# Causal mask as extra rows of the score operands, maxima turned in the other bank, and a half unit of hidden moved ahead of h

### What does this kernel compute?

```python
def attention(x, Wq, bq, Wk, bk, Wv, bv, Wo, bo):      # cut
    ...
    logits = jnp.einsum('bhqd,bhkd->bhqk', q, k) / jnp.sqrt(jnp.float32(D))
    causal = jnp.triu(jnp.ones((Tt, Tt), dtype=bool), 1)
    logits = jnp.where(causal, -jnp.inf, logits)
    attn = jax.nn.softmax(logits, axis=-1)
    ...

x = x + recurrence(layernorm(x))
x = x + ffn(layernorm(x))         # silu(x @ up) * (x @ gate) @ down, ternary weights
x = x + attention(layernorm(x))
x = x + ffn(layernorm(x))
```

### Which lines change?

The causal mask of the second 128 queries is no longer a product of its own. The stacks get 26 more rows, written once, whose product adds a large negative power of two to later keys; the scores of these queries then read 125 rows instead of 96. The three rows of the maxima lie in between, so they are zeroed in the query stack by one more transfer for each batch. The maxima are turned in `ffn_side` in the loop, where TensorE no longer waits for x1 ahead of it, but waits for ScalarE's copy before it transposes norm 1 into the same bank. VectorE does the second unit's first half of `hidden` ahead of `normalise(1, ...)`, and GpSimd waits for that norm before `hidden_low(1, b - 1, 0)`.

```diff
@@ -34,6 +34,13 @@
     NG = H // HG
     SLOT = HG * T + HG * P
     CR = 6 * HD
+    MB, MHIGH, MLOW = 5, 23, 2
+    NM = -(-P // MB)
+    CX, CM = CR + 3, CR + 3 + NM
+    K_POW = [MHIGH - 60 + p * (MHIGH + MLOW) for p in range(MB)]
+    Q_POW = [MHIGH - p for p in K_POW]
     LN_EPS, Q_EPS = 1e-5, 1e-8
     UP = 2.0 ** 11
     KHID = 0.25 / (UP * UP)
@@ -82,6 +89,7 @@
         ident = sb("ident", [P, P], F32)
         ident_b = sb("ident_b", [P, P], BF16)
         causal = sb("causal", [P, P], BF16)
+        later = sb("later", [NM, 2, T], BF16)
         ones = sb("ones", [P, P], F32)
         expo = sb("expo", [P, 2], F32)
         wsum = sb("wsum", [P, 4], F32)
@@ -225,6 +233,8 @@
         s_ms = sem("max_rows_ready")
         s_mr = sem("max_rows_in")
         s_odd = sem("odd_ones_in")
+        s_later = sem("mask_rows_ready")
+        s_rows = sem("mask_rows_in")
         s_lt = sem("logits_t_done")
         s_exp = sem("exp_done")
         s_msk = sem("masked")
@@ -249,7 +259,7 @@
             return g // 2 * (H // 2) + 2 * slot + g % 2
 
         N2 = 2 * NG
-        ST = 16 * (len(Q_PART) + len(K_PART))
+        ST = 16 * (len(Q_PART) + len(K_PART) + 1)
         maps = [
             (bu_w[:, :, :, :], b_maps.rearrange("(k p) m n -> p k m n", p=P)),
             (c_w[:, :], c_maps),
@@ -293,6 +303,15 @@
                 sp.wait_ge(s_h[0], q * TT)
                 sp.dma_start(xin[:, :, :], x_v[q]).then_inc(s_x, 16)
 
+            def mask_rows(odd, m):
+                sp.dma_start((q_st, k_st)[m][odd][CX:CM],
+                             later[:, m].unsqueeze(1).to_broadcast([NM, H, T])).then_inc(s_rows, 16)
+            def zero_rows(odd):
+                sp.dma_start(q_st[odd][CR:CX].rearrange("a h (u p) -> a (h u) p", p=P),
+                             later[0:CX - CR, 0, 0:P].unsqueeze(1).to_broadcast([CX - CR, H * TT, P])).then_inc(s_st, 16)
             def stack(odd, m, a):
                 part = (Q_PART, K_PART)[m]
                 for c in range(len(part)):
@@ -303,6 +322,8 @@
 
             def first_stacks():
                 sp.wait_ge(s_quant[2], NE // 2)
+                mask_rows(0, 0)
+                zero_rows(0)
                 for m in range(2):
                     for a in range(3):
                         sp.wait_ge(s_first, m * 4 + (1, 3, 4)[a])
@@ -310,6 +331,7 @@
 
             def stacks(q, odd):
 
+                zero_rows(odd)
                 for a, ready in enumerate((s_p0, s_p1, s_p2)):
                     sp.wait_ge(ready, q)
                     for m in range(2):
@@ -329,6 +351,10 @@
                 sp.wait_ge(s_ones, 1)
                 sp.wait_ge(s_quant[1], NE // 2)
                 sp.dma_start(k_st[1][CR:CR + 3], k_even[CR:CR + 3]).then_inc(s_odd, 16)
+                sp.wait_ge(s_later, 1)
+                mask_rows(0, 1)
+                mask_rows(1, 0)
+                mask_rows(1, 1)
                 first_stacks()
 
             def second_trip():
@@ -434,6 +460,17 @@
                     settled(pool)
                     g.affine_select(out=blocks, in_=blocks, compare_op=ALU.is_ge, fill=0.0, base=0,
                                     pattern=[[0, HG], [1, P]], channel_multiplier=-1).then_inc(s_msk, 1)
+            def later_rows():
+                link(g.memset(later[:, :, :], 0.0))
+                for p in range(MB):
+                    for m, first, power in ((1, p + 1, 2.0 ** K_POW[p]), (0, p, -2.0 ** Q_POW[p])):
+                        ins = g.affine_select(out=later[:, m, P:T], in_=later[:, m, P:T], compare_op=ALU.is_ge,
+                                              fill=power, base=first - 1, pattern=[[-1, P]], channel_multiplier=MB)
+                    link(ins)
+                g.affine_select(out=later[:, 0, P:T], in_=later[:, 0, P:T], compare_op=ALU.is_ge, fill=0.0,
+                                base=MB - 1, pattern=[[-1, P]], channel_multiplier=MB).then_inc(s_later, 1)
 
             g.memset(ones[:, :], 1.0)
             g.memset(ident_b[:, :], 0.0)
@@ -449,6 +486,7 @@
             pool.wait_ge(s_maps, 16 * len(maps))
             skip(0, apart=True)
             norm_rstd(1, 0)
+            later_rows()
 
             def first_trip():
                 hidden_low(0, 0, 0)
@@ -490,6 +528,8 @@
                 norm_rstd(2, b + 1)
                 if rec:
                     norm_rstd(1, b + 2)
+                    pool.wait_ge(s_h[1], b * TT + 3 * TT)
                 hidden_low(1, b - 1, 0)
                 mask(b, 0)
                 hidden_low(1, b - 1, 1)
@@ -566,9 +606,9 @@
                                        bias=(bq4, bk_c)[m][:, t:t + 1], scale=(HD ** -0.5, 1.0)[m])
                 ins.then_inc(s_qkb, 1)
 
-            def max_turned(q):
+            def max_turned(q, src=att_side):
                 act.wait_ge(s_mt, q + 1)
-                a.copy(nmax_t[:, :], att_side[0:3 * H, 0:P].bitcast(BF16)).then_inc(s_ms, 1)
+                a.copy(nmax_t[:, :], src[0:3 * H, 0:P].bitcast(BF16)).then_inc(s_ms, 1)
 
             def exp(q, k):
                 if k >= 2:
@@ -675,7 +715,7 @@
                 tanh(1, b - 1, 0)
                 copy_hT(2, b + 1)
                 tanh(1, b - 1, 1)
-                max_turned(b)
+                max_turned(b, ffn_side)
                 biased(b + 1, 0)
                 high(1, b - 1, 0)
                 biased(b + 1, 1)
@@ -1086,10 +1126,10 @@
                 if rec:
                     residual1(b + 2)
                     moments(1, b + 2, x1)
-                hidden(1, b - 1, (1,))
+                hidden(1, b - 1, (1, 2))
                 if rec:
                     normalise(1, b + 2, x1)
-                hidden(1, b - 1, (2, 3))
+                hidden(1, b - 1, (3,))
                 part0(b + 1)
                 if rec:
                     low(1, b + 2)
@@ -1266,14 +1306,10 @@
                     pe.wait_ge(s_vr, q + 1)
                 else:
                     pe.wait_ge(s_max, q * N2 + 2 * (g - back) + 1)
-                m2 = causal[:, :].unsqueeze(1).to_broadcast([P, 2, P])
-                for j in range(HG // 2):
-                    t_.matmul(dst[:, j, :].rearrange("p (h k) -> p h k", h=2)[:, :, P:T], ident_b[:, :], m2,
-                              start=True, stop=False, skip_group_check=True)
-                    for hh in range(2):
-                        hd = head(g, 2 * j + hh)
-                        ins = t_.matmul(dst[:, j, hh * T:(hh + 1) * T], q_st[odd][0:CR, hd, P:T], k_st[odd][0:CR, hd],
-                                        start=False, stop=(hh == 1), skip_group_check=True)
+                for hh in range(HG):
+                    hd = head(g, hh)
+                    ins = t_.matmul(dst[:, hh // 2, (hh % 2) * T:(hh % 2 + 1) * T], q_st[odd][0:CM, hd, P:T],
+                                    k_st[odd][0:CM, hd], start=True, stop=True)
                 ins.then_inc(s_s, 1)
                 if g:
                     pe.wait_ge(s_max, q * N2 + 2 * (g - back) + 2)
@@ -1287,11 +1323,11 @@
                                     start=False, stop=(hh == HG - 1), skip_group_check=True)
                 ins.then_inc(s_s, 1)
 
-            def turn_max(q):
+            def turn_max(q, out=att_side):
                 pe.wait_ge(s_mp, q * 4 + 4)
                 settled(pe)
                 for t in range(TT):
-                    ins = t_.transpose(att_side[0:3 * H, t * P // 2:(t + 1) * P // 2].bitcast(BF16),
+                    ins = t_.transpose(out[0:3 * H, t * P // 2:(t + 1) * P // 2].bitcast(BF16),
                                        nmax_p[:, t].rearrange("p a h -> p (a h)"), ident_b[:, :])
                 ins.then_inc(s_mt, 1)
 
@@ -1454,13 +1490,12 @@
                 up_gate(1, b - 1, (3,))
                 pe.wait_ge(s_max, b * N2 + N2 - 1)
                 project(b + 1, 0)
-                if rec:
-                    pe.wait_ge(s_x1, b + 3)
-                turn_max(b)
+                turn_max(b, ffn_side)
                 project(b + 1, 1)
                 up_gate(1, b - 1, (4,))
                 if rec:
-                    pe.wait_ge(s_hi[2], b + 2)
+                    pe.wait_ge(s_ms, b + 1)
                     transpose_norm(1, b + 2)
                 pe.wait_ge(s_qkb, b * 2 + 4)
                 logits_t(b, 0, odd)
@@ -1524,6 +1559,7 @@
 
             first_trip()
             pe.wait_ge(s_ones, 1)
+            pe.wait_ge(s_rows, 64)
             second_trip()
             pe.wait_ge(s_odd, 16)
             with nc.tensor.Fori(1, B - 4, 2) as b:
```

### Where does the old version spend its time?

One profiled execution on the slowest core, in us unless ns is written; L12 is line 12 of the kernel. 1 busy time (PEld: TensorE's weight loads), 2 busy tenths in 40 slices (PEclk: granted clock), 3 DMA queues, 4 the chain that ended last, 5 costly groups with the idle time before them and its releaser, 6 DMA issues.

```text
span 408.4 us, 8750 instructions
## 1 busy us (share of the span) xinstructions
PE 377.5 (92%) x3205; PEld 286.0 (70%) x3205; DVE 352.1 (86%) x691; ACT 175.8 (43%) x290; POOL 197.4 (48%) x256
## 2 busy tenths in 40 slices
PE   6988988789999999999999999999999999988987
PEld 2455666556876888678876888688866877565575
DVE  7889798878999999899989998999988875987755
ACT  3873241281339141843257134814174326603523
POOL 5226345175436761677328642675257432821623
PEclk9999999999999999999999999999999999999999
DMA  6900193076007610391009300660029001820000
GB/s 189 344 9 0 30 127 50 10 98 83 2 2 91 68 53 2 51 108 51 0 2 124 55 26 2 83 71 27 2 44 115 28 2 37 107 42 2 2 28 26
DMA packets 22732, 22.39 MB, mean 55 GB/s; under 512 B 2603, under 2 KB 22187, under 8 KB 22699
## 3 DMA queue, kind: packets, MB, share of 16 engines
q1 hardware_dynamic: 22702, 21.99, 33.1%
HBM read 7.08 MB, written 2.10 MB: 22 GB/s over the span
## 4 chain that ended last, share of the span: by engine, by line
DVE 38%; PE 33%; issue 11%; POOL 8%; ACT 4%; DMA 3%; SPq 1%; DVEq 1%; POOLq 0%; ACTq 0%
PE ffn_ps L1226 8%; PE ffn_side L1239 6%; DVE h L746 5%; DVE nmax L864 5%; DVE nmax L867 4%; DVE up L794 4%; POOL pexp L435 3%; PE att_side L1343 3%; PE att_side L1330 3%; PE att_ps L1258 3%; DVE hid L799 2%; PE att_ps L1251 2%; DVE stats L735 2%; DMA k_even<-parts 2%; ACT pexp L580 2%
## 5 line engine op out<-in xcount | busy, mean ns | idle before, releaser
L417 POOL TENSOR_TENSOR hid_lo<-hid,hid_hi 128x512 f16<-128x512 f32 x63 | 74.4, 1184 | 73.0 <-ACT hid_hi L553 58.5
L548 ACT ACTIVATE th<-ffn_ps,k_tanh 128x512 f32<-128x512 f32 x64 | 44.5, 695 | 81.8 <-PE ffn_ps L1226 59.1
L435 POOL TENSOR_SCALAR_AFFINE_SELECT pexp<-pexp 128x512 f32<-128x512 f32 x64 | 54.0, 870 | 23.2 <-ACT pexp L580 23.1
L794 DVE SCALAR_TENSOR_TENSOR up<-th,ffn_ps 128x512 f32<-128x512 f32 x64 | 43.4, 678 | 12.2 <-ACT th L548 12.0
L580 ACT ACTIVATE pexp<-att_ps 128x1024 f32<-128x1024 f32 x64 | 48.9, 827 | 4.2 <-PE att_ps L1307 4.2
L553 ACT CAST hid_hi<-hid 128x512 f16<-128x512 f32 x60 | 37.6, 627 | 28.8 <-PE ffn_side L1239 14.3
L799 DVE SCALAR_TENSOR_TENSOR hid<-up,ffn_ps 128x512 f32<-128x512 f32 x64 | 43.8, 684 | 4.0 <-PE ffn_ps L1226 0.4
L1239 PE MATMUL ffn_side<-wd_q,hid_hi 128*128 128x256 f16 x192 | 43.5, 273 | 1.9 <-DVE wd_q L983 1.5
L392 POOL TENSOR_SCALAR vs<-mv 128x2 f32<-128x2 f32 x32 | 6.5, 203 | 78.0 <-DVE mv L740 51.1
L1239 PE MATMUL ffn_side<-wd_q,hid_lo 128*128 128x256 f16 x192 | 43.4, 272 | 0.0
L864 DVE TENSOR_REDUCE nmax<-att_ps 128x4 f32<-128x1024 f32 x30 | 36.6, 1220 | 1.7 <-PE att_ps L1275 1.6
(11 more groups left out here) (222 smaller groups left out, 888.5 us busy)
## 6 DMA issues: line engine op xcount, KB each, us to landing
w_f<-parts SPq DMA_DIRECT2D x48, 128.0 KB, 4.8
q_even<-parts SPq DMA_DIRECT2D x24, 128.0 KB, 4.4
k_even<-parts SPq DMA_DIRECT2D x24, 128.0 KB, 5.8
xin<-in_x SPq DMA_DIRECT2D x8, 256.0 KB, 2.8
out<-x SPq DMA_DIRECT2D x7, 256.0 KB, 2.2
w_f<-in_w_up SPq DMA_DIRECT2D x1, 1024.0 KB, 8.1
w_f<-in_w_gate SPq DMA_DIRECT2D x1, 1024.0 KB, 10.2
w_f<-in_w_down SPq DMA_DIRECT2D x1, 1024.0 KB, 12.7
```

Source lines behind the costliest of these rows:

```text
L417: g.tensor_tensor(hid_lo[:, 2 * u:2 * u + 2], hid[:, u % 2], hid_hi[:, 2 * u:2 * u + 2], ALU.subtract).then_inc(s_hlo[f], 1)
L435: g.affine_select(out=blocks, in_=blocks, compare_op=ALU.is_ge, fill=0.0, base=0, pattern=[[0, HG], [1, P]], channel_multiplier=-1).then_i ...
L548: a.activation(th[:, u % 2], ffn_ps[2 * u % 3][:, :], ACT.Tanh, scale=k_tanh[:, 0:1]).then_inc(s_th[f], 1)
L794: v.scalar_tensor_tensor(up1[:, u % 2], th[:, u % 2], 1.0, ffn_ps[k % 3][:, :], ALU.add, ALU.mult).then_inc(s_up1[f], 1)
```

### How fast was the old version?

| | |
|---|---|
| time, median of 3 executions | 410.29 us (410.24 to 411.95) |
| profiled execution: time / span of the trace | 410.13 / 408.4 us |
| TensorE (PE) busy | 377.5 us, 92% |
| VectorE (DVE) busy | 352.1 us, 86% |
| GpSimd (POOL) busy | 197.4 us, 48% |
| ScalarE (ACT) busy | 175.8 us, 43% |
| chain that ended last, share of the span | DVE 38%, PE 33%, issue 11%, POOL 8% |

### What happened to the run time?

New time over old: 0.9898, so faster.

| | before | after |
|---|---|---|
| time, median | 411.08 us (410.24 to 411.95) | 406.72 us (405.16 to 406.86) |
| ratio, 95% interval | | 0.9898 (0.9879 to 0.9917) |
| profiled execution: time / span | 410.13 / 408.4 us | 406.69 / 405.0 us |
| TensorE / VectorE / GpSimd busy | 377.5 / 352.1 / 197.4 us | 374.0 / 350.5 / 201.7 us |

The kernel became 4.4 us faster (411.08 - 406.72), 1.0%. The executions lie on two levels about 1.6 us apart: 410.2 and 411.9 us before, 405.2 and 406.8 us after; in the kernel after they go with the clock that TensorE was granted, as shown further down.

A forecast was written before the change was run, and what follows sets the result against it. The prediction took a chain of waits, through VectorE and later TensorE alone, to bound a trip of about 44 us. Savings of 3.4 us for h1 and 1.5 us for masks sum to 4.9 us: 405.3 us, range 401.5 to 408.8 us.

The forecast's parts named there:

- h1 beside hid_lo: Loop, VectorE's h1: 0.73 us instead of 1.58 us once GpSimd's hid_lo waits; net 3.4 us over five trips.
- The other bank for nothing: Turned maxima in the loop: TensorE's 0.23 us wait for x1 goes, but the transposes wait for h1 anyway; counted nothing.
- The half unit of hidden ahead of h1: VectorE ahead of h1: the moved work takes 0.67 us against 0.50 us idle, so h1 starts 0.17 us later.
- The mask products: Score groups on TensorE: only the first group's two, 0.11 us each, lie on the chain; 1.5 us over seven batches.
- the products removed elsewhere: Mask products of the other score groups: removing them frees TensorE where it mostly waits or runs ahead; no gain counted.
- The strongest way to the other side: Mask-row setup and transfers delay the first batch, delayed hid_lo and masks undo h1's gain: 413 us; slower had chance 0.07.

### Why was the prediction right, and where a step of it was not?

The time fell from 411.08 to 406.72 us, to 0.9898 (0.9879 to 0.9917) of what it was; the forecast was 405.3 us, with a range of 401.5 to 408.8 us. The main cause is that GpSimd now waits with its subtraction hid_lo until VectorE has finished the normalised h1. Without that one wait, and with the rest of the change in place, the kernel took 409.72 us, and a trip of the loop (from the first split of one batch's maxima to that of the next) 44.17 us instead of 43.42 us.

- **h1 beside hid_lo: right in the mechanism, and the size came out partly by luck.** The forecast said that h1 takes 0.73 us instead of 1.58 us once hid_lo does not run beside it, and that it ends 0.68 us earlier. h1 takes 0.73 us. It ends 4.51 us behind the first split of the maxima (209.84 + 0.73 - 206.06) where it ended 5.34 us behind it (210.03 + 1.58 - 206.27): 0.83 us earlier, since the half unit of hidden ahead of it delays it by 0.02 us and not by the 0.17 us that were counted. The stage gains less than that, because TensorE is now the last to reach it: the transposed logits start 4.99 us behind the split (211.05 - 206.06) instead of 5.68 us (211.95 - 206.27), 0.69 us earlier. The stretching did not vanish, it moved: the cast of qk into parts now runs beside hid_lo and takes 1.37 us instead of 0.69 us, off the chain. The product of hidden that reads PSUM (it starts at 210.48 us, hid_lo at 210.75 us) kept its 0.68 us beside hid_lo. The Trainium skill, "SBUF — State Buffer", § Who interferes with whom, says that VectorE in its two-port modes, which plain scalar operations and casts can enter, and GpSimd share one pair of ports, and that the later of the two is blocked; the rows agree, h1 at 0.73 and 1.58 us and the cast at 0.69 and 1.37 us.
- **The other bank for nothing: wrong.** The forecast gave TensorE's saved wait of 0.23 us for x1, the sum that h1 normalises, no price, since the transposes behind it wait for h1 anyway. That held for the h1 of before. With h1 early, TensorE reaches the transposes last, and its wait counts: with the maxima turned in the first bank again, behind the wait for x1, and all else changed, a trip took 43.67 us, 0.25 us more. With GpSimd's wait for h1 put into the kernel before and nothing else, a trip fell from 44.46 to 43.95 us, 0.51 us and not 0.68 us. So it took two parts of the change to get the size that was forecast for one.
- **The half unit of hidden ahead of h1: worth nothing either way.** With it beside GpSimd's wait a trip took 43.96 us, without it 43.95 us. It fills VectorE's idle 0.50 us, which was not what ended the stage.
- **The mask products: about right in the trip, and lost again ahead of the loop.** The forecast took 0.22 us for each of seven batches, those of the first score group alone. With the mask rows alone a trip fell by 0.30 us; 0.22 us of it is TensorE's shorter first score group, and the other 0.08 us lies behind it in VectorE's stretch of the maxima, from there to the recurrence (9.21 us before, 9.13 us with the mask rows alone), and was not followed further. The other six mask products of a trip, 0.11 us each, were rightly given no price, though TensorE is busy for 92% of the span.
- **What the forecast missed: the clock.** It held that the products removed elsewhere cost nothing and bring nothing. In the second trip, ahead of the loop, TensorE waits for VectorE's maxima between the score groups. In the profiled execution of the kernel after, the granted clock fell there to 0.50, and the query projection took 3.66 us instead of 1.99 us. With ten idle products in those waits the clock stayed at 1.00 and the kernel took 405.09 us, 5.3 us under the kernel before (410.35 us in the same comparison). With the mask rows alone the loss ate nearly the whole gain: 410.04 us against 410.35 us.
- **The strongest way to the other side, a late first batch and a late hid_lo: not seen.** The setup of the mask rows on GpSimd delays its first hid_lo by 0.54 us (29.27 to 29.81 us). Batch 0 reached its maxima at 77.31 us instead of 77.06 us, but a kernel without mask rows had 77.30 us too. The transfer that zeroes three rows starts at 209.16 us and takes 0.75 us on its queue, some 20 us ahead of the next scores. The delayed hid_lo ends at 211.91 us, and GpSimd still waits 0.94 us for the first exponential before it masks.

Together: 0.51 us for GpSimd's wait, 0.25 us for the other bank on top of it and 0.30 us for the masks make 1.06 us, against the 1.04 us that a trip lost. In time, the forecast's sum of 4.9 us lies close to the 5.3 us of the kernel that kept its clock, but two of its terms were off in opposite directions: GpSimd's wait with the half unit of hidden brought 2.57 us (410.35 - 407.78) where 3.4 us were counted, and the other bank 1.1 us where nothing was.

Two things are left open. The whole change without its mask rows was not run, so what they bring beside the other parts rests on this sum. And that the missing mask products are what let the clock fall is likely and not shown. A mean clock of 0.996 or less stands in 16 of the 29 executions of the kernels with mask rows and no idle products, in none of the 4 with idle products, but also in 9 of the 47 of kernels that still have the mask products; the kernel before has 5 such among 33, and they are its five longest, 411.77 to 412.46 us. Where the clock fell in those no trace shows.

### What carries over to other kernels?

Where an instruction on the chain lasts twice as long as the same one elsewhere, look at what runs beside it on another engine, and try letting that engine wait: here GpSimd had the slack for it (0.94 us left before its first mask), the wait brought 0.51 us in a trip by itself, and without it the other bank and the new order were worth nothing. A wait that ends early enough behind one chain can get a price once that chain is shortened, so price the parts of a change together and not each against the old chain. And before products are taken out of a stage where TensorE mostly waits, look at the granted clock behind it: the products may be what holds the clock.

### What did the runs show of the hardware?

The clock of TensorE fell to 0.50 behind a stage in which it waited 1.37, 0.69 and 1.24 us between short score groups, and stayed at 1.00 with idle products put into these waits (what was left of them: 0.51, 0.27 and 0.37 us). With waits of 1.14, 0.65 and 1.18 us and longer score groups, in the kernel before, it stayed at 1.00. It fell in the same stage in the profiled executions of all four kernels that have the mask rows and no such products, and in none of the three profiled ones that lack the mask rows, one execution of each. It is not in every execution: of the four of the kernel after, three had a mean clock of 0.995 or 0.996 and 406.7 to 406.9 us, and one had 0.999 and 405.16 us.

The two `tensor_scalar` instructions of h1, 128x256 float32 each, took 0.73 us in the five kernels in which GpSimd's `tensor_tensor` of 128x512 waits for them, and 1.57 to 1.58 us in the three in which it runs beside them (batch 3 of each); the GpSimd instruction took 1.16 us behind them and 1.19 to 1.21 us beside them. The four products of a score group took 0.11 us each with 96 and with 125 rows.
